# Feed-forward products in fp32 in place of three bf16 parts, and the causal mask from mask rows in place of GpSimd selects

### Which function is being tuned?

```python
# x (8, 256, 128); 16 heads of 8; feed-forward width 512
x = x + attn(cond(x, cond_512, ...), ...)
x = x + ffn(cond2(x, cond_512, ...), ...)

# attn
att = einsum('bhqd,bhkd->bhqk', rope(q), rope(k)) / sqrt(8)
att = softmax(where(tril(ones((t, t), bool)), att, -inf))
y = einsum('bhqk,bhkd->bhqd', att, v)
return y_as_btc @ Wo.T + bo

# cond2: weights and bias decoded for each batch entry
out = einsum('bsd,bde->bse', x, weight) + bias[:, None, :]

# ffn, with bw = mean|w| * sign(w)
h = gelu(einsum('bsd,hd->bsh', x, bw1) + b1, approximate=False)
out = einsum('bsh,dh->bsd', h, bw2) + b2
```

### What was edited?

The exponentials' scores now contract over all 128 rows where keys and queries share a block of 128 positions, so each unit's product of 256 columns becomes two of 128. The mask constants become a tree of three-way splits: 63 rows from 65 on, and one row more for each block (50 and 51); the selects on GpSimd and their semaphore go. The feed-forward products of all pairs are done on O2 and HS in fp32, and all splits of them, the second evaluation of the GELU into bf16 included, go; HS has two buffers.

```diff
 MASK0 = 65
+MASK1 = MROW + 2
...
-        ROWSB = sb("ROWSB", [P, 3, P], BF16)
-        ROWSQ, ROWSK, IDB = (ROWSB[:, i, :] for i in range(3))
+        ROWSB = sb("ROWSB", [P, 5, P], BF16)
+        ROWSQ, ROWSK = (ROWSB[:, 2 * i:2 * i + 2, :].rearrange("p t q -> p (t q)") for i in range(2))
+        IDB = ROWSB[:, 4, :]
...
-        SG1 = sb("SG1", [P, F], BF16)
-        SG2 = sb("SG2", [P, F], BF16)
+        SG1F = sb("SG1F", [P, F])
         SG2F = sb("SG2F", [P, F])
-        O2P = sb("O2P", [P, 2, 3, 2 * L], BF16)
...
-        HS = PX[:, 3:5, :].rearrange("p m (n t) -> p (m n) t", n=2)
-        HP = [PX[:, m:m + 3, :].rearrange("p m t -> p (m t)").bitcast(BF16)
-              .rearrange("p (n i t) -> p n i t", n=NF, i=3) for m in (0, 7)]
+        HS = [PX[:, m:m + 2, :].rearrange("p m (n t) -> p (m n) t", n=2) for m in (3, 0)]
...
                         h = 8 * half + 2 * w + i
-                        m = mm(out[:, i * L:(i + 1) * L], KS[s][0:KST, h, 0:P], QS[s][0:KST, h, :],
+                        mm(out[:, i * L:i * L + P], KS[s][:, h, 0:P], QS[s][:, h, 0:P], start=True, stop=True)
+                        m = mm(out[:, i * L + P:(i + 1) * L], KS[s][0:KST, h, 0:P], QS[s][0:KST, h, P:L],
                                start=True, stop=True)
                 else:
                     for i in range(4):
                         h = 8 * half + 4 * (w - 4) + i
-                        m = mm(out[:, i * P:(i + 1) * P], KS[s][0:KST, h, P:L], QS[s][0:KST, h, P:L],
+                        m = mm(out[:, i * P:(i + 1) * P], KS[s][:, h, P:L], QS[s][:, h, P:L],
                                start=True, stop=True)
                 m.then_inc(st_psum, 1)
...
-                    pe.wait_ge(mask_done, 6 * b + 3 * half + 3)
+                    pe.wait_ge(exp_done, 12 * b + 6 * half + 6)
...
             def h_product(p, n):
                 if p == 0 and n == 0:
-                    pe.wait_ge(sign_ready, 3)
+                    pe.wait_ge(sign_ready, 2)
                     pe.wait_ge(wb_ready, N_WB)
                 if p == 0 and n == 1:
                     pe.wait_ge(exp_done, 12 * B)
-                pe.wait_ge(o2_parts, 5 * (p + 1))
-                wait(pe, h_sb, 2 * (NF * (p - 1) + n + 1) if p else 0)
-                for i in range(3):
-
-                    m = mm(PH[n][:, :], SG1[:, n * P:(n + 1) * P], O2P[:, p % 2, i, :], start=(i == 0),
-                           stop=(i == 2))
-                m.then_inc(h_psum, 1)
+                pe.wait_ge(o2_ready, 2 * (p + 1))
+                wait(pe, h_sb, NF * (p - 1) + n + 1 if p else 0)
+                mm(PH[n][:, :], SG1F[:, n * P:(n + 1) * P], O2[:, p % 2, :], start=True, stop=True) \
+                    .then_inc(h_psum, 1)
...
             def f_product(p, n):
                 if n == 0:
                     wait(pe, f_scaled, p - 1)
-                if n % 2 == 0:
-                    pe.wait_ge(h_third, 2 * p + n // 2 + 1)
-                else:
-                    pe.wait_ge(h_split, 3 * (2 * p + n // 2 + 1))
-                for i in range(3):
-                    m = mm(PF[p % 2][:, :], SG2[:, n * P:(n + 1) * P], HP[p % 2][:, n, i, :],
-                           start=(n == 0 and i == 0), stop=(n == NF - 1 and i == 2))
+                pe.wait_ge(h_sb, NF * p + n + 1)
+                m = mm(PF[p % 2][:, :], SG2F[:, n * P:(n + 1) * P], HS[p % 2][:, n, :],
+                       start=(n == 0), stop=(n == NF - 1))
                 if n == NF - 1:
                     m.then_inc(f_psum, 1)
...
             def signs():
                 act.wait_ge(in_ffn, 32)
-                nc.scalar.activation(SG1[:, :], W12[:, 0, :], ACT.Sign).then_inc(sign_ready, 1)
-                nc.scalar.activation(SG2[:, :], W12[:, 1, :], ACT.Sign).then_inc(sign_ready, 1)
+                nc.scalar.activation(SG1F[:, :], W12[:, 0, :], ACT.Sign).then_inc(sign_ready, 1)
                 nc.scalar.activation(SG2F[:, :], W12[:, 1, :], ACT.Sign).then_inc(sign_ready, 1)
...
                 wait(act, f_psum, p - 1)
-                if p and n % 2 == 0:
-                    act.wait_ge(h_third, 2 * (p - 1) + n // 2 + 1)
-                elif p:
-                    act.wait_ge(h_split, 3 * (2 * (p - 1) + n // 2 + 1))
-                if p == 1 and n == 0:
-                    act.wait_ge(o_psum, 2 * B)
-                for dst in (HS[:, n, :], HP[p % 2][:, n, 0, :])[:1 if p == LAST else 2]:
-                    nc.scalar.activation(dst, PH[n][:, :], ACT.Gelu, scale=ALPHA[:, n:n + 1],
-                                         bias=VEC[:, V_B1 + n:V_B1 + n + 1]).then_inc(h_sb, 1)
-
-            def second_part(p, n):
-                act.wait_ge(h_rest, 2 * p + n // 2 + 1)
-                nc.scalar.activation(HP[p % 2][:, n, 1, :], HS[:, n, :], ACT.Copy).then_inc(h_second, 1)
...
             take_out(B - 1, 1)
-            second_part(0, 0)
             hidden(0, 3)
             hidden(1, 0)
-            second_part(0, 2)
             hidden(1, 1)
             take_heads(B - 1)
-            hidden(1, 2)
-            second_part(1, 0)
-            hidden(1, 3)
-            second_part(1, 2)
-            for n in range(4):
-                hidden(2, n)
-            second_part(2, 0)
-            second_part(2, 2)
-            for n in range(4):
-                hidden(3, n)
+            for n in range(2, 4):
+                hidden(1, n)
+            for p in (2, 3):
+                for n in range(4):
+                    hidden(p, n)
...
-            def causal(b, u):
-
-                pool.wait_ge(exp_done, 12 * b + 2 * u + 2)
-                px = PX[:, 6 * (b % 2) + u, :]
-                if u % 3 < 2:
-                    v, n = px.rearrange("p (h q) -> p h q", h=4)[:, :, 0:P], 4
-                else:
-                    v, n = px.rearrange("p (h q) -> p h q", h=8), 8
-                pool.affine_select(out=v, in_=v, compare_op=ALU.is_ge, fill=0.0, base=0,
-                                   pattern=[[0, n], [1, P]], channel_multiplier=-1).then_inc(mask_done, 1)
...
-            def split_hidden(p, n):
-                i = 2 * p + n // 2
-                pool.wait_ge(h_sb, 2 * (NF * p + n + 1))
-                pool.tensor_tensor(HS[:, n, :], HS[:, n, :], HP[p % 2][:, n, 0, :], ALU.subtract) \
-                    .then_inc(h_split, 1)
-                pool.wait_ge(h_split, 3 * i + 1)
-                pool.tensor_scalar(HP[p % 2][:, n, 1, :], HS[:, n, :], 1.0, 1.0, ALU.mult, ALU.mult) \
-                    .then_inc(h_split, 1)
-                pool.wait_ge(h_split, 3 * i + 2)
-                pool.tensor_tensor(HP[p % 2][:, n, 2, :], HS[:, n, :], HP[p % 2][:, n, 1, :], ALU.subtract) \
-                    .then_inc(h_split, 1)
-
-            for p in range(LAST):
-                for n in (1, 3):
-                    split_hidden(p, n)
...
                 for S, R in ((QS, ROWSQ), (KS, ROWSK)):
-                    v.tensor_copy(S[i][:, :, :].rearrange("p h (t q) -> p (h t) q", q=P),
-                                  R[:, :].unsqueeze(1).to_broadcast([P, H * T, P])).then_inc(rows_set, 1)
+                    v.tensor_copy(S[i][:, :, :], R.unsqueeze(1).to_broadcast([P, H, L])).then_inc(rows_set, 1)
...
                 if p == 0:
                     dve.wait_ge(o_psum, 2 * (B - 1))
+                wait(dve, h_psum, NF * (p - 1))
                 for i in range(2):
                     b = 2 * p + i
                     v.tensor_scalar(O2[:, p % 2, i * L:(i + 1) * L], PIN[:, i * L:(i + 1) * L],
-                                    BB[:, b:b + 1], None, ALU.add).then_inc(o2_parts, 1)
-
-            def split_o2(p):
-
-                dve.wait_ge(o2_parts, 5 * p + 2)
-                wait(dve, h_psum, NF * (p - 1))
-                parts = O2P[:, p % 2]
-                v.tensor_copy(parts[:, 0, :], O2[:, p % 2, :]).then_inc(o2_parts, 1)
-                dve.wait_ge(o2_parts, 5 * p + 3)
-                v.tensor_tensor(O2[:, p % 2, :], O2[:, p % 2, :], parts[:, 0, :], ALU.subtract) \
-                    .then_inc(o2_parts, 1)
-                dve.wait_ge(o2_parts, 5 * p + 4)
-                v.tensor_copy(parts[:, 1, :], O2[:, p % 2, :]).then_inc(o2_left, 1)
-                dve.wait_ge(o2_left, p + 1)
-                v.tensor_tensor(parts[:, 2, :], O2[:, p % 2, :], parts[:, 1, :], ALU.subtract) \
-                    .then_inc(o2_parts, 1)
-
-            def hidden_rest(p, n):
-                dve.wait_ge(h_sb, 2 * (NF * p + n + 1))
-                v.tensor_tensor(HS[:, n, :], HS[:, n, :], HP[p % 2][:, n, 0, :], ALU.subtract) \
-                    .then_inc(h_rest, 1)
-
-            def third_part(p, n):
-                dve.wait_ge(h_second, 2 * p + n // 2 + 1)
-                v.tensor_tensor(HP[p % 2][:, n, 2, :], HS[:, n, :], HP[p % 2][:, n, 1, :], ALU.subtract) \
-                    .then_inc(h_third, 1)
...
             normalise(B - 2, 1)
-            split_o2(0)
             residual(B - 2)
             take_o2(1)
-            split_o2(1)
```

(109 more changed lines are left out.)

### Where does the old version spend its time?

The page is one execution under the profiler, slowest core; times in us unless marked ns, Lnnn a source line. Parts: engine busy times, 40 slices in busy tenths (PEclk is TensorE's granted clock), DMA queues, the critical chain, the costliest instruction groups (busy, mean ns, idle before and its releaser), DMA issues.

```text
span 211.6 us, 4133 instructions
## 1 busy us (share of the span) xinstructions
PE 162.9 (77%) x1503; PEld 110.4 (52%) x1506; DVE 163.6 (77%) x261; ACT 120.9 (57%) x240; POOL 102.6 (48%) x108
## 2 busy tenths in 40 slices
PE   2383459697999599599599599859799797198793
PEld 1131235385667478487377477646677443153252
DVE  1284698976967997997986986994965967979973
ACT  2533415865558467566565657644647599489150
POOL 6030590515934672772782772371433329938800
PEclk9998555967679799889979969996999999889699
DMA  4999597055217127035134433600000000000022
GB/s 98 392 312 210 144 205 150 5 150 102 76 29 152 29 74 155 5 99 132 28 104 84 76 89 65 150 1 5 0 5 3 0 3 0 0 3 2 0 99 99
DMA packets 13379, 17.63 MB, mean 83 GB/s; under 512 B 1639, under 2 KB 11223, under 8 KB 12421
## 3 DMA queue, kind: packets, MB, share of 16 engines
q1 hardware_dynamic: 13359, 17.37, 32.7%
HBM read 10.56 MB, written 5.37 MB: 75 GB/s over the span
## 4 chain that ended last, share of the span: by engine, by line
PE 47%; DVE 28%; ACT 8%; DMA 7%; issue 4%; POOL 3%; SPq 1%; ACTq 0%; DVEq 0%
PE POUT L445 8%; DVE MX L984 6%; PE PSM L392 6%; PE PST L424 6%; DVE RS L969 5%; PE PSM L390 4%; POOL RC L864 3%; PE POUT L449 3%; PE PST L429 3%; ACT PX L811 3%; DMA parts<-PARTS 3%; DMA KS<-parts 2%; DMA X<-xT 2%; PE PIN L373 2%; DVE PX L1103 2%
## 5 line engine op out<-in xcount | busy, mean ns | idle before, releaser
L984 DVE TENSOR_REDUCE MX<-PSM 128x2 f32<-128x512 f32 (+1 forms) x96 | 61.9, 683 | 13.3 <-PE PSM L392 13.0
L887 POOL TENSOR_SCALAR_AFFINE_SELECT PX<-PX 128x512 f32<-128x512 f32 (+1 forms) x48 | 42.2, 888 | 50.9 <-ACT PX L698 50.9
L698 ACT ACTIVATE PX<-PST 128x512 f32<-128x512 f32 x96 | 52.3, 595 | 9.2 <-PE PST L429 4.9
L392 PE MATMUL PSM<-KS,QS 128*128 128x128 bf16 x256 | 38.6, 241 | 2.6 <-DMA KS<-parts 2.2
L390 PE MATMUL PSM<-KS,QS 65*128 65x128 bf16 x128 | 24.7, 246 | 12.0 <-DVE MX L984 12.0
L392 PEld LDWEIGHTS PSM<-KS,QS 128*128 128x128 bf16 x256 | 23.6, 108 | 7.5 <-DMA KS<-parts 2.9
L424 PE MATMUL PST<-QS,KS 65*128 65x256 bf16 x128 | 26.0, 289 | 0.5 <-DMA QS<-NM 0.5
L969 DVE TENSOR_TENSOR RS<-QK,ROPE 64x512 f32<-64x512 f32 x16 | 21.5, 1344 | 5.4 <-ACT QK L676 5.0
L445 PE MATMUL POUT<-PX,VA 128*32 128x256 f32 x256 | 22.3, 424 | 1.3 <-DVE X L1011 1.3
L390 PEld LDWEIGHTS PSM<-KS,QS 65*128 65x128 bf16 x128 | 14.0, 111 | 16.7 <-DVE MX L984 14.4
L864 POOL TENSOR_TENSOR RC<-QK,ROPE 128x512 f32<-128x512 f32 x8 | 12.1, 1512 | 21.4 <-ACT QK L676 21.4
(11 more groups left out here) (101 smaller groups left out, 312.1 us busy)
## 6 DMA issues: line engine op xcount, KB each, us to landing
parts<-PARTS SPq DMA_DIRECT2D x32, 128.0 KB, 2.0
KS<-parts SPq DMA_DIRECT2D x8, 256.0 KB
QS<-parts SPq DMA_DIRECT2D x8, 256.0 KB
QS<-parts SPq DMA_DIRECT2D x8, 128.0 KB
KS<-parts SPq DMA_DIRECT2D x8, 128.0 KB
PX<-wdec SPq DMA_DIRECT2D x1, 967.5 KB, 7.0
X<-xT SPq DMA_DIRECT2D x1, 768.0 KB, 9.4
outT<-PX SPq DMA_DIRECT2D x3, 256.0 KB, 2.4
```

What stands on the lines that cost most here:

```text
L392: m = mm(out[:, at:at + P], QS[s][:, h, q], KS[s][:, h, q], start=True, stop=True)
L698: nc.scalar.activation(PX[:, 6 * (b % 2) + u // 2, 512 * (u % 2):512 * (u % 2) + 512], PST[(12 * b + u) % 3][:, :], ACT.Exp, scale=float(D ...
L887: pool.affine_select(out=v, in_=v, compare_op=ALU.is_ge, fill=0.0, base=0, pattern=[[0, n], [1, P]], channel_multiplier=-1).then_inc(mask_ ...
L984: v.tensor_reduce(MX[:, b % 2, t, h0:h0 + nh], PSM[(12 * b + n) % 3][:, :].rearrange("p (h k) -> p h k", h=nh), AX.X, ALU.max) \
```

### How fast was the old version?

| what | before |
|---|---|
| time, median of 3 runs | 213.89 us (211.5 to 214.08) |
| the profiled execution, its own time | 213.34 us |
| its span | 211.6 us |
| busy TensorE / weight loads | 162.9 us (77%) / 110.4 us (52%) |
| busy VectorE | 163.6 us (77%) |
| busy ScalarE | 120.9 us (57%) |
| busy GpSimd | 102.6 us (48%) |
| GpSimd's selects (L887), 48 | 42.2 us, mean 888 ns |
| VectorE's rotary products (L969), 16 | 21.5 us, mean 1344 ns |
| VectorE's rotary sum (L977) in 60 to 140 us | mean 682 ns |
| granted TensorE clock, 30 to 60 / 80 to 160 / 180 to 190 / 190 to 200 us | 0.67 / 0.91 / 0.83 / 0.87 |

### What was predicted before the run?

In attention TensorE was taken as nearly full, except idle behind VectorE's rotary products once in each of five steps. Sum: 213.9 - 3.8 (attention) - 5 (tail) = 205, or 203.5 us with a better clock; range 197 to 209.

### Did it help?

Faster: a run takes 8.9% less time than it did.

| what | before | changed |
|---|---|---|
| time, median of 4 | 213.84 us | 196.38 us |
| ratio, with its 95% interval | | 0.911 (0.899 to 0.924) |
| the profiled execution, its own time / its span | 213.34 / 211.6 us | 197.55 / 195.4 us |
| busy TensorE | 162.9 us (77%) | 159.9 us (82%) |
| busy VectorE | 163.6 us (77%) | 126.2 us (65%) |

The kernel became 17.5 us faster by the medians; the forecast was 10.3 us, with a range of 197 to 209 us. Every ratio in this document compares only executions within 1.5% of their kernel's fastest: for the changed kernel those of 193.63 and 195.21 us, while the profiled one, 197.55 us, is not among them.

A forecast was written before the change was run, and what follows sets the result against it.

The forecast's parts named there:

- Two products of 128 columns cost as much as one of 256, the longer contraction nothing: Attention's masked scores: two products of 256 columns take 0.22 us, four of 128 columns 0.23 us, so splitting adds no stream time.
- The selects stretch VectorE's second rotary product by 0.75 us in each of five steps: Attention steps preparing a later batch: without selects beside the product (1.46 us), about 0.75 us back per step, 3.8 us together.
- The clock is worth 1.5 us: If shorter idleness also lifts the granted clock of 0.91, the time is somewhat less than 205 us: 203.5 us.
- Attention gains only in the five steps with a rotary product: Attention: the gain counted was 0.75 us in each of the five steps that prepare a later batch, 3.8 us.
- The fp32 products lengthen TensorE's work and yet shorten the tail by 5 us: Tail: 28 products add 6 to 8 us of TensorE, but waits for splits and half-speed stretches go; end 5 us earlier.
- The other side, half clock through 10 us of fp32 work and an end at 218 us: Nothing returns in attention; TensorE at half clock ends the tail 4 us later, 218 us; chance of slower 0.04.

### Why the forecast had the right direction and too small a size

The change took 17.5 us off (213.84 to 196.38 us), and the forecast was 10.3 us: 5 us in the tail, 3.8 us in attention by shorter waits, and 1.5 us for a better clock. The measured time lies 0.6 us below the stated range of 197 to 209 us. Between the traces the tail shrank by 5.5 us and attention by 10.3 us, so what was too small is the forecast for attention.

The main cause of the measured gain is that GpSimd's selects are gone from beside VectorE in the attention steps. With the selects put back on a tile that nobody reads, the changed kernel took 205.90 us, 9.5 us more, and its attention steps were 8.7 us longer, its tail the same; with the mask rows alone, the kernel before took 199.82 us against 214.0 us.

**Two products of 128 columns cost as much as one of 256, the longer contraction nothing: right.** Four masked products of 128 columns over 128 rows take 0.22 us, as four over 65 rows did (0.23 us) and as two of 256 columns did (0.22 us).

**The selects stretch VectorE's second rotary product by 0.75 us in each of five steps: right, but in four of them.** Beside a select it took 1.46 us, without it 0.68 us, and middle steps of about the same granted clock became 0.7 us shorter (16.7 to 16.04 us). In the first of the five steps the two rotary products took 0.69 and 1.65 us before as after, so the term is 4 x 0.78 = 3.1 us and not 3.8 us. The Trainium skill says in "SBUF — State Buffer", section "Who interferes with whom", that a VectorE instruction with two SBUF inputs contends with a GpSimd instruction that reads SBUF; the trace agrees, with those two durations. What the stretched product brings with it, longer idle time of TensorE and a lower clock, is the next term.

**The clock is worth 1.5 us: wrong, this is the term that was mis-sized.** The profile before gives a granted clock of 0.91 from 80 to 160 us. I took it as a level, where it is one stretch at half clock in each step, behind TensorE's idle time. A step without such a stretch takes 14.51 us where one with it takes 16.04, so a stretch costs 1.5 us, twice what the slow product itself costs. Of the 10.3 us won in attention the slow products are 3.1 us; the other 7.2 us are left for the clock and for the short instructions of the next paragraph, where the forecast had 1.5 us and nothing. The time at half clock in the attention stage fell from about 24 to 10 us. That the clock sets time here, and does not only follow, was shown in the kernel before: 16 unused products in TensorE's idle time of each of the five steps, with every select and wait kept, brought the clock of the stage to 1.00 and the time from 214.0 to 206.45 us.

**Attention gains only in the five steps with a rotary product: wrong.** Between the last cosine product (117.29 us before, 110.68 us after) and the first conditioned product the stage shrank by another 4 us, of which the slow product of the last of the five steps explains 0.8. The clock there rose from 0.92 to 0.96, and the chain of waits of the kernel before has VectorE's short splits of the maxima there, on 128x16 elements, also slowed beside a select. One took 1.11 us and ended within 0.05 us of the select's end; where GpSimd stands idle it takes 0.17 us:

```profile
132.93 1.11 DVE MP L993
...
132.91 1.09 POOL L887 TENSOR_SCALAR_AFFINE_SELECT PX<-PX 128x1024 f32<-128x1024 f32 x1 [0.34 <-ACT PX L698]
```

Selects are not the only company that does this. At that place the chain of the changed kernel also goes through such a split, of 2.23 us, beside a sum that GpSimd does on the decoded weights; the kernel before paid 2.30 us for the same pair at 139.72 us.

```profile
124.35 2.23 DVE MP L929
...
124.17 2.36 POOL L854 TENSOR_TENSOR UT<-UT,VDEC 30x1032 f32<-30x1032 f32 x1 [5.78 <-DMA UT<-decoded]
```

How the 3.3 us left here divide between the clock and the short splits is not shown.

**The fp32 products lengthen TensorE's work and yet shorten the tail by 5 us: right.** The tail shrank by 5.5 us, and by as much with the fp32 products alone (51.80 to 46.23 us), where the kernel took 206.09 us. An fp32 product of 512 columns takes 0.86 us, three bf16 passes 0.65 us; 28 such products at 0.21 us more are 5.9 us, but TensorE's busy time in the tail grew from 38.6 to 41.1 us only, since it runs at 1.00 and no longer at 0.93. And its long waits are gone: 2.02 us for a split, and 4.40 us for a normalisation that stood behind a split in VectorE's order.

**The other side, half clock through 10 us of fp32 work and an end at 218 us:** did not come; the tail's clock was 1.00.

What stays open is which idle times end in a half-clock stretch. In the changed kernel idle times of 1.7 us did so in every second step. With VectorE's stretch lengthened by 0.6 us, without GpSimd, three of four steps lost clock instead of two, and the kernel took 199.53 us, within the range of a kernel that pays for the added work alone; and an idle time of 2.29 us passed without a stretch there. With the selects on the tile that nobody reads, two idle times of the same length had different ends: the step with the first kept a clock of 1.00 (15.68 us), the step with the second had 0.90 (16.86 us).

```profile
70.27 0.23 PE L384 MATMUL PSM<-KS,QS 65*128 65x128 bf16 x1 [2.47 <-DVE MX L937]
...
85.95 0.23 PE L384 MATMUL PSM<-KS,QS 65*128 65x128 bf16 x1 [2.48 <-DVE MX L937]
```

So the length of the idle time alone does not decide it. What a stretch costs is shown, its condition is not.

### What carries over to other kernels?

Look at the granted clock step by step, not as the mean of a stage: 0.9 can be one stretch at half clock per step, which here cost 1.5 us each. Price an engine off the chain also by whom it slows: put back where nobody waits for them, GpSimd's selects still cost 9.5 us. Where TensorE stands idle while splits are prepared for it, fewer and dearer products can be the shorter way, here by 5.5 us.

### What was not expected of the hardware?

Sixteen unused products of 256 columns in each of five idle stretches made the kernel before 7.6 us faster, with the granted clock of the attention stage at 1.00 in place of 0.89.

A VectorE instruction on 128x16 elements took 1.11 us beside a select of 1.09 us and 0.17 us where GpSimd stood idle; the one behind it took 2.23 us beside a GpSimd sum of 2.36 us.

A longer idle time did not always cost clock: TensorE's timeline of the kernel with the lengthened VectorE stretch has 2.29 us idle in a step whose granted clock was 1.00,

```profile
83.74 0.23 PE L384 MATMUL PSM<-KS,QS 65*128 65x128 bf16 x1 [2.29 <-DVE MX L920]
```

while the 1.70 us shown for the changed kernel were followed by a stretch at half clock.
